# Batch variance from sums of products over pixels in an eight-core conv and wavelet block

**Profiler page.** The page is one execution under the profiler, slowest core; times in us unless marked ns, Lnnn a source line. Parts: engine busy times, 40 slices in busy tenths (PEclk is TensorE's granted clock), DMA queues, the critical chain, the costliest instruction groups (busy, mean ns, idle before and its releaser), DMA issues.

```text
span 110.8 us, 2680 instructions; the slowest of 8 cores (109.2 to 110.8 us)
## 1 busy us (share of the span) xinstructions
PE 99.6 (90%) x1097; PEld 69.0 (62%) x1097; DVE 74.3 (67%) x157; ACT 58.3 (53%) x111; POOL 20.4 (18%) x54
## 2 busy tenths in 40 slices
PE   6998978998999999999989999999999979996900
PEld 4412357885769979954479998576725438885600
DVE  0005559996957925846599998999859896633691
ACT  0022076745265005556599489999076898721110
POOL 7600000000600000059600091000006930000000
PEclk9999999999999999999999999999999999999596
DMA  1899999999999999982079999930000000000005
GB/s 21 163 322 271 302 321 298 344 347 333 311 360 314 293 327 350 346 299 83 4 232 237 293 318 321 387 129 6 0 6 0 0 0 0 0 0 0 6 9 192
DMA packets 6655, 20.90 MB, mean 189 GB/s; under 512 B 1128, under 2 KB 1520, under 8 KB 6384
## 3 DMA queue, kind: packets, MB, share of 16 engines
q1 hardware_dynamic: 6064, 17.45, 49.5%
q0 software_dynamic: 432, 3.12, 8.8%
q10 hardware_dynamic: 144, 0.13, 0.3%
HBM read 20.17 MB, written 0.52 MB: 187 GB/s over the span
## 4 chain that ended last, share of the span: by engine, by line
PE 66%; DVE 10%; DMA 10%; ACT 5%; SPq 4%; issue 2%; DVEq 0%
PE psum L663 13%; PE psum L748 12%; PE psum L651 12%; DMA raw<-votec 10%; PE psum L605 9%; PE psum L900 3%; PE psum L583 3%; PE psum L790 2%; DVE X L1429 2%; PE psum L850 2%; PE psum L616 2%; PE psum L574 2%; PE psum L628 1%; PE psum L868 1%; SPq L445 1%
## 5 line engine op out<-in xcount | busy, mean ns | idle before, releaser
L651 PE MATMUL psum<-ht,w_rho_r 128*128 128x360 f32 (+1 forms) x72 | 13.4, 337 | 0.5 <-ACT ht L963 0.5
L651 PEld LDWEIGHTS psum<-ht,w_rho_r 128*128 128x128 f32 x72 | 11.9, 188 | 2.7 <-issue 1.4
L748 PE MATMUL psum<-tiles,zT 128*128 128x288 f32 (+9 forms) x84 | 13.0, 314 | 0.4 <-ACT zT L963 0.4
L748 PEld LDWEIGHTS psum<-tiles,zT 128*128 128x128 f32 x84 | 12.0, 189 | 2.0 <-ACT zT L963 1.3
L605 PE MATMUL psum<-ring,rT 128*128 128x160 f32 (+7 forms) x96 | 11.9, 278 | 0.3 <-ACT rT L963 0.3
L605 PEld LDWEIGHTS psum<-ring,rT 128*128 128x128 f32 x96 | 11.1, 191 | 0.6 <-ACT rT L963 0.5
L663 PE MATMUL psum<-pad_i,w 32*32 32x512 f32 x288 | 10.3, 596 | 0.0
L663 PE MATMUL psum<-pad,w 32*32 32x512 f32 x288 | 10.3, 598 | 0.0
L574 PE MATMUL psum<-X,wto 128*32 128x512 f32 x32 | 8.3, 597 | 0.5 <-DMA X<-x 0.5
L963 ACT ACTIVATE ring<-raw 128x650 fp32r<-128x650 f32 (+5 forms) x6 | 5.0, 826 | 6.9 <-DMA raw<-votec 6.7
L663 PEld LDWEIGHTS psum<-pad_i,w 32*32 32x32 f32 x288 | 6.7, 103 | 2.9
(11 more groups left out here) (193 smaller groups left out, 179.8 us busy)
## 6 DMA issues: line engine op xcount, KB each, us to landing
X<-x SPq DMA_DIRECT2D x7, 512.0 KB, 14.6
early_piece<-rest SPq DMA_DIRECT2D x4, 512.0 KB, 13.2
piece_raw<-rest SPq DMA_DIRECT2D x4, 512.0 KB, 11.9
piece_votes<-rest SPq DMA_DIRECT2D x4, 512.0 KB, 7.8
piece_z<-rest SPq DMA_DIRECT2D x3, 512.0 KB, 9.8
tiles<-votet POOLq DMA_DIRECT2D x1, 1084.0 KB, 13.5
tiles<-votet POOLq DMA_DIRECT2D x1, 1082.0 KB, 16.9
tiles<-votet POOLq DMA_DIRECT2D x1, 880.0 KB, 9.8
```

What stands on the lines that cost most here:

```text
L651: mm = nc.tensor.matmul(o[:, :, c0:c0 + CSEG + pads], w_rho_r[:, wl, s, :], ht4[:, hl, b, :, CZ - CSEG - pads:CZ], start=(first and s == 0 ...
L748: return nc.tensor.matmul(bank[NR * g + r][:, :].rearrange("p (y x) -> p y x", x=WW)[:, y0:y1, x0:x1], zT[:, g, c, l, w, :, :].rearrange(" ...
```

**Timings so far.**

| | us |
|---|---|
| time, median of 3 runs | 112.75 (112.48 to 112.93) |
| span of the profiled execution, slowest core | 110.8 (cores 109.2 to 110.8) |
| TensorE matmul busy | 99.6 (90%) |
| VectorE busy | 74.3 (67%) |
| ScalarE busy | 58.3 (53%) |
| GpSimd busy | 20.4 (18%) |
| chain that ended last | PE 66%, DVE 10%, DMA 10%, ACT 5% |
| moved by DMA | 20.90 MB |

**Task.**

```python
# first block: x is (8, 128, 32, 32), 32 working channels
y    = conv1x1(x, W_to, b_to)
ht   = relu(y) @ vote / total                       # Hough transform, 89 x 30 bins
z    = relu(batchnorm(conv_9x1(ht, W_filt), gamma_f, beta_f))
iht  = (z @ vote.T) / 32
h2   = conv_3x3(concat([y, iht]), W_cat) + b_cat    # 32 channels
v    = x + conv1x1(h2, W_from, b_from)              # 128 channels
mu   = v.mean(axis=(0, 2, 3)); var = ((v - mu) ** 2).mean(axis=(0, 2, 3))
x2   = gamma * (v - mu) * rsqrt(var + 1e-5) + beta
# second block: Haar transform of x2, 1x1 fusion of its bands (fusion_w), spatial and
# channel gates, projection (proj_w), inverse Haar transform, added to x2
```

**Change tried.** The sum of squares of v over pixels is taken apart. With h the bare convolution output and W = W_from, the variance of v is that of x, plus twice the sum over pixels of (W h) x, plus that of (W h)^2, with terms for the means. VectorE transposes h2 (hT), so that pixels lie on partitions; x is loaded a second time with pixels first (xt, 2.1 MB per core). TensorE then accumulates hT times xt and hT times hT; half of the second times W is added to the first, and the result times W, summed over channels, is the spread. Sums and squares of x itself come from bn_stats over 16 half images at several places earlier in VectorE's program. W_from h2 and v are made for the own image alone. The looks at the vote pieces are dealt out anew (13 to ScalarE, two pairs to VectorE), the proj products move to the start of `tail`, and the filler products (`warm`) go from 3 and 6 to 4.

```diff
-WARM_START, WARM_SPREAD, WARM_V, WARM_NORM = 4, 2, 3, 6
+WARM_START, WARM_SPREAD, WARM_NORM = 4, 2, 4
...
-ACT_LOOKS = (0, 1, 2, 3, 4, 5, 6)
-DVE_LOOKS = ((7, 8), (9, 10), (11, 12), (13, 14), (15, 16))
-ACT_FIRST = 2
+EARLY, RAW_SLOTS, Z_SLOTS = 2, 4, 3
+SLOTS = (0, 1, 2, 3, 4, 5, 6, 7, 0, 1, 8, 9, 10, 6, 7, 0, 1)
+ACT_LOOKS = tuple(range(13))
+DVE_LOOKS = ((13, 14), (15, 16))
+ACT_FIRST, ACT_BACK = 2, 4
...
+X_EARLY = (2, 1, 1, 1)
+X_BACK = 7
...
+            for j in range(J // 2):
+                load_xt(j)
...
+            for j in range(J // 2, J):
+                load_xt(j)
...
+                    nc.tensor.matmul(bank[ZAGG_BANK][:, 2:3], wfrom[0:CW, :], vec[0:CW, V_BCAT:V_BCAT + 1], start=True, stop=True,
+                                     tile_position=(0, 0)).then_inc(sem("vconst_ps"), 1)
...
-                pe.wait_ge(sem("h2_act"), due("h2_act", 1, run))
-                project_from(0)
-                pe.wait_ge(sem("h2_act"), due("h2_act", 3, run))
-                pe.wait_ge(sem("h2_dve"), due("h2_dve", 2, run))
-                nc.tensor.matmul(bank[2 * NQT - 1][:, 0:J], wfrom[:, :], hsum[:, :], start=True, stop=True).then_inc(sem("vlin_ps"), 1)
-                project_from(1)
-                pe.wait_ge(sem("x_lo"), 3)
-                add_x(0)
-                pe.wait_ge(sem("v_sb"), due("v_sb", 3, run))
-                project_from(2)
-                add_x(1)
-                pe.wait_ge(sem("v_sb"), due("v_sb", 4, run))
-                pe.wait_ge(sem("vsq"), due("vsq", 3, run))
-                project_from(3)
-                add_x(2)
-                pe.wait_ge(sem("v_sb"), due("v_sb", 5, run))
-                o = 1
-                pe.wait_ge(sem("v_sb"), due("v_sb", 6, run))
-                warm(WARM_V)
...
+                def project_own():
+                    for q in range(G):
+                        mm = nc.tensor.matmul(bank[q][:, :], wfrom[CW * q:CW * q + CW, :], h2[CW * q:CW * q + CW, OWN, :],
+                                              start=True, stop=True, tile_position=(CW * q, 0), skip_group_check=True)
+                    mm.then_inc(sem("own_ps"), 1)
+                def gram_x(j):
+                    if run:
+                        pe.wait_ge(sem("xt_again"), 16 * J)
+                    else:
+                        pe.wait_ge(sem(f"xt_in{j}"), 16)
+                    for n in range(NPT):
+                        t = n % 4
+                        mm = nc.tensor.matmul(bank[GRAM_X_BANK][CW * t:CW * t + CW, 0:C], hT[:, j, n, :], xt(j)[:, n, :],
+                                              start=(j == 0 and n < 4), stop=(j == J - 1 and n >= NPT - 4),
+                                              tile_position=(0, CW * t), skip_group_check=True)
+                    if j == J - 1:
+                        mm.then_inc(sem("gram_x_ps"), 1)
+                def gram_h(j):
+                    for n in range(NPT):
+                        t = n % 4
+                        mm = nc.tensor.matmul(bank[GRAM_H_BANK][CW * t:CW * t + CW, 0:CW], hT[:, j, n, :], hT[:, j, n, :],
+                                              start=(j == 0 and n < 4), stop=(j == J - 1 and n >= NPT - 4),
+                                              tile_position=(0, CW * t), skip_group_check=True)
+                    if j == J - 1:
+                        mm.then_inc(sem("gram_h_ps"), 1)
                 if run == 0:
-                    pe.wait_ge(sem("vbn"), 2)
                     pe.wait_ge(sem("diag_s"), 4)
                     pe.wait_ge(sem("l1_in"), 16 * 4)
                     for k in range(4):
-                        mm = nc.tensor.matmul(bank[2][:, C * k:C * k + C], proj[:, k, :], diag_s[:, k, :], start=True, stop=True)
+                        mm = nc.tensor.matmul(bank[PROJ_BANK][:, C * k:C * k + C], proj[:, k, :], diag_s[:, k, :], start=True, stop=True)
                     mm.then_inc(sem("proj_ps"), 1)
+                pe.wait_ge(sem("hT"), due("hT", 1, run))
+                gram_x(0)
+                pe.wait_ge(sem("h2_act"), due("h2_act", 2, run))
+                project_own()
+                pe.wait_ge(sem("hT"), due("hT", 2, run))
+                gram_x(1)
+                gram_h(0)
+                gram_h(1)
+                pe.wait_ge(sem("hT"), due("hT", 3, run))
+                gram_h(2)
+                pe.wait_ge(sem("hT"), due("hT", 4, run))
+                gram_h(3)
+                pe.wait_ge(sem("h2_act"), due("h2_act", 4, run))
+                nc.tensor.matmul(bank[V_BANK][:, 0:J], wfrom[:, :], hsum[:, :], start=True, stop=True).then_inc(sem("vlin_ps"), 1)
+                gram_x(2)
+                pe.wait_ge(sem("gram_half"), due("gram_half", 1, run))
+                nc.tensor.matmul(bank[GRAM_X_BANK][0:CW, 0:C], gram_half[:, :], wfrom[:, :], start=False, stop=False,
+                                 tile_position=(0, 0), skip_group_check=True)
+                gram_x(3)
+                o = WARM_BANK
+                pe.wait_ge(sem("prod"), due("prod", 1, run))
+                nc.tensor.matmul(bank[V_BANK][:, 8:9], prod[:, :], two_nth[:, :], start=True, stop=True) \
+                    .then_inc(sem("spread_of_v_ps"), 1)
+                warm(WARM_NORM)
+                if run == 0:
                     pe.wait_ge(sem("diag_b"), 2)
                 pe.wait_ge(sem("fus_sum"), 2)
-                pe.wait_ge(sem("vbn"), due("vbn", 4, run))
-                warm(WARM_NORM)
+                pe.wait_ge(sem("v_sb"), due("v_sb", 2, run))
...
-            for n in range(X_ACT):
-                nc.scalar.activation(psum[:, 0:2, :], part_of(X[:, n, :], None), ACT.Identity,
-                                     accum_out=xs[:, n:n + 1]).then_inc(sem("xs_act"), 1)
-                act.wait_ge(sem("xs_act"), n + 1)
+            look_at_pieces(ACT_BACK)
             act.wait_ge(sem("iht_ps"), 3)
             iht_to_pad(2, "iht_sb")
-            copy(ident_r[:, :], ident[:, :])
-            act.wait_ge(sem("iht_ps"), 4)
-            for n in range(3):
-                copy(x_hi[:, n, :], X[:, X_ADDED + n, :]).then_inc(sem("x_hi"), 1)
-            look_at_pieces(len(ACT_LOOKS) - ACT_FIRST)
-            def h2_act(j, run, **sums):
-                act.wait_ge(sem("h2_ps"), due("h2_ps", j + 1, run))
-                nc.scalar.activation(h2[:, j, :], bank[4 + j][:, :], ACT.Identity,
-                                     bias=vec[:, V_BCAT:V_BCAT + 1], **sums).then_inc(sem("h2_act"), 1)
+            look_at_pieces(len(ACT_LOOKS) - ACT_FIRST - ACT_BACK)
...
-                h2_act(0, run)
-                h2_act(1, run, accum_out=hsum[:, 1:2])
-                h2_act(3, run, accum_out=hsum[:, 3:4])
+                for j in (1, 0, 3, 2):
+                    act.wait_ge(sem("h2_ps"), due("h2_ps", j + 1, run))
+                    if j % 2 == 0:
+                        act.wait_ge(sem("hT"), due("hT", j + 1, run))
+                    nc.scalar.activation(h2[:, j, :], bank[4 + j][:, :], ACT.Identity, accum_out=hsum[:, j:j + 1]) \
+                        .then_inc(sem("h2_act"), 1)
+                if run == 0:
+                    act.wait_ge(sem("proj_ps"), 1)
+                    copy(proj[:, :, :].rearrange("p k n -> p (k n)"), bank[PROJ_BANK][:, :]).then_inc(sem("proj_s"), 1)
+                act.wait_ge(sem("gram_h_ps"), due("gram_h_ps", 1, run))
+                nc.scalar.activation(gram_half[:, :], bank[GRAM_H_BANK][:, 0:CW], ACT.Copy, scale=0.5).then_inc(sem("gram_half"), 1)
...
+            def x_stats(count):
+                for _ in range(count):
+                    n = next(x_halves_seen)
+                    if n < X_HALVES:
+                        b, h = n // 2, n % 2
+                        V.bn_stats(xst[:, n, :], X[:, b, 512 * h:512 * h + 512]).then_inc(sem("x_stats"), 1)
...
+            x_stats(X_EARLY[0])
             ht4_lo(4)
             ht4_lo(5)
             z_stats(3)
+            x_stats(X_EARLY[1])
             ht4_lo(6)
             ht4_lo(7)
-            for b in range(J, B):
+            for b in range(J, B - 1):
                 z_stats(b)
+            x_stats(X_EARLY[2])
...
+            x_stats(X_EARLY[3])
             dve.wait_ge(sem("zagg"), 2)
             V.tensor_scalar(small[:, 5:6], bank[ZAGG_BANK][:, 1:2], 1.0 / nz, EPS, ALU.mult, ALU.add).then_inc(sem("zvar_ok"), 1)
             link(V.tensor_scalar(small[:, 9:10], small[:, 2:3], -1.0, vec[:, V_BFILT:V_BFILT + 1], ALU.mult, ALU.subtract))
+            dve.wait_ge(sem("vconst_ps"), 1)
+            V.tensor_tensor(small[:, 25:26], bank[ZAGG_BANK][:, 2:3], vec[:, V_BFROM:V_BFROM + 1], ALU.add).then_inc(sem("vconst"), 1)
...
-            for n in range(X_ACT, B):
-                link(V.tensor_reduce(xs[:, n:n + 1], X[:, n, :], AX.X, ALU.add))
+            for h in range(2):
+                dve.wait_ge(sem(f"x_in{J - 1}_{h}"), 16)
+            for b in range(J, B):
+                dve.wait_ge(sem(f"x_in{b}"), 16)
+            x_stats(X_BACK)
```

(186 more changed lines are left out.)

9 lines of the change are left out of this document (2 added, 7 removed).

**Effect.** Run time went up by 6.2%.

The kernel after the change took 120.37 us (median of 7 runs, 118.94 to 120.85), the kernel before 112.68 us: a ratio of 1.0624 (95% interval 1.0586 to 1.0662), 7.7 us slower by the medians. The prediction was 113.2 us with 111.4 to 115.1 as its range: the direction was right, by luck as will be seen, and the size was not.

A forecast was written before the change was run, and what follows sets the result against it. TensorE was to bound the stage: from 81.9 us, proj 1.1, products 8.2, own projection 0.9, linear and half-Gram 0.6, weights to variance 0.9 gave 93.6, some 0.6 us later. Forecast 113.2 us, range 111.4 to 115.1.

The forecast's parts named there:

- TensorE becomes the one engine that sets the end of the stage: Between conv end and variance: with 64 x-products and 64 h-products, two records each, TensorE alone was to set the stage's end.
- Groups of 32 columns overlap at short streams, 36 ns for a record of the x-products: x-products on TensorE: spread over four column groups that overlap, they were to take 36 ns a record, 4.6 us.
- 28 ns for a record of the h-products, 3.6 us in all: h-products on TensorE: 28 ns a record, the time of the packed transposes, was taken, giving 3.6 us.
- Proj products on the path, 1.1 us: Start of the stage after the conv: the four proj products, formerly in a wait, now precede the first x-product, 1.1 us.
- The stage comes out 0.6 us longer: From conv end at 81.9 us, the summed steps put vvar_ok at 93.6 us, some 0.6 us later than before.
- Elsewhere little moves … the 2.1 MB more to load should land before the products that read it: Outside the stage: x's statistics mostly fall into waits, the added load lands in time, the first norm may cost 0.1 us.
- The way to the other side, records cheaper than assumed (28 and 20 ns), 111.3 us: TensorE's products: x-records at 28 ns and h-records at 20 ns would take 2.0 us off the sum, giving 111.3 us.

**Why the prediction was wrong, and what the loss is.**

**Main cause.** The change loads x a second time, pixels first: 25.13 MB go through the DMA engines instead of 20.90. They stay full to about 86 us instead of 73 us, over the second half of the 3x3 convolution, where TensorE uses up a 16 KB block of instructions in about 4.5 us. There the instruction packets came 6 to 8 us apart instead of 4 to 5, TensorE stood still for 3.0 to 4.6 us per core, and on seven of eight cores its clock fell, in the second stop or shortly behind it, from 2.4 to 1.2 GHz for 3.4 to 10.2 us. That the bytes do it is shown from both sides. With as many bytes taken out of the late loads as the change had added (half of the transposed x and four pieces of the vote matrix), the same changed program took 111.81 us against 112.69 for the kernel before (ratio 0.991, 0.9879 to 0.9942) and had no stop in the conv. With 4.2 MB of useless loads added in the same stretch the old program took 122.44 us (120.36 in its shortest run) and stopped in the conv on every core. So the bytes are enough for the loss and needed for it. That late instruction packets are the link is read from the traces: the profiles of the four kernels that stop have 39 stops in the conv, on all their cores together, and each of them ended 1.0 to 1.5 us after the end of an instruction packet. No run delays the packets alone.

**How the 6.3 us of span come together** (slowest cores, 110.8 and 117.1 us). From the end of the back projection to the end of the 3x3 conv it grew from 12.8 us (69.05 to 81.89) to 18.9 us (68.57 to 87.47): 4.0 us of stops, and most of the rest in its last seven records, which took 1.93 us at 1.2 GHz; on the one core that kept 2.4 GHz they took 1.06 us, and within an unbroken run seven records take 0.25 us. The way from there to the variance took 12.1 us instead of 11.2, where the changed program with 4.2 MB left out took 9.7 at full clock. That is 7.0 us more; 0.5 us go off because this core came to the conv earlier, and 0.2 us because the rest behind the variance was shorter. How much of the measured loss is the clock can't be read exactly, since clock and stop come together. The one core that kept 2.4 GHz ended at 113.1 us, with stops of 3.2 us; the same core ended at 109.0 us in the changed program with 4.2 MB left out, so about 4 us came without any loss of clock. The other cores ended 2.7 to 4.0 us after it, with stops that differ from its own by at most 1.5 us.

**Point by point.**

- *TensorE becomes the one engine that sets the end of the stage*: right; in the changed program with 4.2 MB of late loads left out (below: undisturbed) its records stand end to end from the conv to the last x-products, but for one stop of 0.6 us among them.
- *Groups of 32 columns overlap at short streams, 36 ns for a record of the x-products*: right, and close. 32 records took 1.01 us, 32 ns each, some 0.4 us less in all than the predicted 4.6.
- *28 ns for a record of the h-products, 3.6 us in all*: too much. 128 records took 1.28 us, 10 ns each. The nearest row (28 ns, a stream of 360 columns) held no bound for a stream of 32. This made the predicted stage 2.3 us too long.
- *Proj products on the path, 1.1 us*: right (1.09 us) at full clock; 2.00 us on the slowest core after the change.
- *The stage comes out 0.6 us longer*: wrong. It came out 1.4 us shorter in the undisturbed kernel (9.7 us for 11.2, from the conv's end to the variance). The h-products are the mis-sized term; against them stands a stop of 0.6 to 1.0 us for instructions that the sum hadn't.
- *"Elsewhere little moves … the 2.1 MB more to load should land before the products that read it"*: this is the step that failed; it put the cost of the load, and any change in the conv ahead of the stage, at nothing. The size was off by two, here and in the description of the change (4.2 MB: x itself is 8 x 128 x 1024 x 4 bytes). And the question was the wrong one. The transposed x did land in time, TensorE never waited for it. What came late was TensorE's own instruction stream, in a stage that reads no late data at all: the stretch from the back projection's end to the conv's end, taken as unchanged, grew by 6.1 us on the slowest core.
- *The way to the other side, records cheaper than assumed (28 and 20 ns), 111.3 us*: that mechanism is real (32 and 10 ns, and 111.81 us undisturbed), but it was overrun.

The forecast was slower and so was the measurement, but for a reason that the prediction didn't have: its 0.5 us rested on a stage that in truth became faster. The right direction was luck.

Left open: whether the instruction packets wait in the DMA engines' queues or for HBM. The traces show that they start late while data flow, not behind what. Open too is what share of the loss the fall of the clock has on each core.

**What to carry to other kernels.**

Before adding a load to an idle stretch of the DMA engines, look at what TensorE does there. A stage of many small matmuls (here 36 ns per record on 32x32 tiles) uses up a 16 KB block of instructions every 4.5 us and needs its next block on time; long matmuls (154 ns per record in the back projection, 12.95 us for 84) ran beside full DMA engines without a stop. And an idle time put down to "issue" inside a run of equal matmuls is to be held against the DMA row and the instruction queue's packets before it is put down to the program.

**What the runs showed of the hardware.**

- Matmul records of 128x32 weights and a 32-column stream, spread over four column groups, went at 10 ns each (128 in 1.28 us); with a 128-column stream at 32 ns (32 in 1.01 us).
- Instruction blocks can be late with idle DMA engines too: in the changed program with as many bytes as before, TensorE stopped for 0.6 to 1.0 us in its last x-products on every core, at a DMA share of 0.02. Ahead of that stand the h-products, 128 records with their weight loads (256 instructions, a block's worth) in 1.28 us; that they used up the instructions too fast is a reading, not tested.
- TensorE went on 1.0 to 1.5 us after a late packet's end, not at once (packet from 76.0 to 77.0 us, next record at 78.26; packet from 83.2 to 84.1 us, next record at 85.55).
- A stop of 2.3 to 3.1 us in otherwise dense matmul work was followed by 1.2 GHz on seven of eight cores. Stops of 0.4 to 1.7 us, in the kernel without the late pair of transposed x, left the proj products of the slowest core at 1.09 us, their time at 2.4 GHz. With 2.1 MB of the vote matrix left out instead, one core of eight fell to 1.2 GHz for 3.4 us behind a stop of 1.7 us, and a core with a stop of 1.8 us did not.
